# Other blocks for the second layer's steps of chunks 1 to 4, and for their flushes, in a two-layer graph attention kernel

### What does this kernel compute?

```python
# x [8192, 128] f32, adj [8192, 8192] int32, about 0.2% ones on average
def L0(x, adj, W, b, a):
    h = tanh(x @ W + b);  e = (h @ a)[:, 0]
    mask = adj > 0                       # and the rows of h with a sum other than 0
    w = where(mask, exp(e[None, :] - rowmax), 0)
    return (w / sum(w, 1)) @ (x @ W)
def L1(x, adj, W, a):
    h = x @ W
    e = leaky_relu((h @ a[:128])[:, None] + (h @ a[128:])[None, :], 0.01)
    return elu(softmax(where(adj > 0, e, -1e12), axis=1) @ h)
x = layernorm(x + L0(x, adj, ...))
x = layernorm(x + L1(x, adj, ...))
```

### What was edited?

The three tables get six rows: chunk 0, chunks 1, 2, 3 and 4, and chunk 5 and later. The rows of chunk 0 and of chunk 5 and later hold what chunk 0 and chunk 2 and later had. The look-up takes the last row by the length of the table.

```diff
-STEPS_VEC = (15, 16, 17, 18, 24, 25, 26, 27), (13, 14, 15, 16, 17, 18, 19, 20), (6, 6, 7, 8, 9, 9, 10, 11)
-STEPS_PE = (16, 17, 18, 19, 25, 26, 27, 28), (14, 15, 16, 17, 18, 19, 20, 21), (7, 8, 8, 9, 11, 11, 12, 13)
-FLUSH_VEC = (21, 30), (18, 22), (10, 14)
+STEPS_VEC = ((15, 16, 17, 18, 24, 25, 26, 27), (13, 14, 16, 17, 19, 21, 22, 24), (10, 11, 13, 14, 16, 18, 19, 20),
+             (9, 10, 11, 12, 14, 15, 16, 18), (7, 8, 9, 10, 12, 13, 14, 15), (6, 6, 7, 8, 9, 9, 10, 11))
+STEPS_PE = ((16, 17, 18, 19, 25, 26, 27, 28), (14, 15, 17, 18, 20, 22, 23, 25), (11, 12, 14, 15, 17, 19, 20, 21),
+            (10, 11, 12, 13, 16, 17, 18, 19), (8, 9, 10, 11, 14, 14, 15, 16), (7, 8, 8, 9, 11, 11, 12, 13))
+FLUSH_VEC = (21, 30), (19, 26), (16, 22), (14, 20), (12, 17), (10, 14)
...
         found = []
         for c in range(max(n // B - 3, 0), min(n // B, C - 1)):
-            at = times[min(c, 2)]
+            at = times[min(c, len(times) - 1)]
             found += [(c, s) for s in range(len(at)) if n == (c + 1) * B + at[s]]
         return found
```

### What did one profiled run look like?

One profiled execution on the slowest core, in us unless ns is written; L12 is line 12 of the kernel. 1 busy time (PEld: TensorE's weight loads), 2 busy tenths in 40 slices (PEclk: granted clock), 3 DMA queues, 4 the chain that ended last, 5 costly groups with the idle time before them and its releaser, 6 DMA issues.

```text
span 900.0 us, 24265 instructions; the slowest of 8 cores (889.2 to 900.0 us)
## 1 busy us (share of the span) xinstructions
PE 726.5 (81%) x10782; PEld 675.8 (75%) x10782; DVE 709.6 (79%) x1277; ACT 179.7 (20%) x394; POOL 231.8 (26%) x127
## 2 busy tenths in 40 slices
PE   7978969888878879787878968787887888787893
PEld 2667868777868778687877868787886878777873
DVE  0599768898786886978688697878779697878967
ACT  4669951010010101001010100101010010102025
POOL 0000013345123060602306060431506051240600
PEclk9999999998999999999999999999999999999997
DMA  8989999998999999999999999999999999999900
GB/s 263 340 278 305 337 340 345 317 338 264 296 334 337 313 341 337 336 324 332 319 316 337 325 335 324 334 341 330 342 317 343 335 337 323 339 342 332 327 3 24
DMA packets 44376, 279.11 MB, mean 310 GB/s; under 512 B 5232, under 2 KB 6640, under 8 KB 11760
## 3 DMA queue, kind: packets, MB, share of 16 engines
q1 hardware_dynamic: 43552, 277.43, 92.3%
q10 hardware_dynamic: 720, 0.13, 0.1%
HBM read 277.02 MB, written 0.52 MB: 308 GB/s over the span
## 4 chain that ended last, share of the span: by engine, by line
DVE 36%; DMA 28%; PE 26%; issue 6%; ACT 2%; POOL 1%; DVEq 0%; SPq 0%; ACTq 0%
DMA raw<-adj 27%; DVE masks L982 16%; PE psum L489 15%; PE psum L560 6%; DVE late L1127 6%; DVE late L1145 2%; DVE late L1096 2%; PE psum L408 2%; POOL late L1313 1%; DVE y L1014 1%; DVE stats L994 1%; ACT own L703 1%; PE psum L426 1%; DVE rows L987 1%; DVE late L1076 1%
## 5 line engine op out<-in xcount | busy, mean ns | idle before, releaser
L489 PE MATMUL psum<-rows,masks 128*128 128x129 f16 (+1 forms) x8192 | 529.8, 223 | 147.1 <-DVE masks L982 134.4
L489 PEld LDWEIGHTS psum<-rows,masks 128*128 128x128 bf16 x8192 | 497.3, 99 | 169.6 <-DVE masks L982 163.7
L982 DVE TENSOR_SCALAR masks<-raw,wg 128x2048 bf16<-128x2048 int32 (+1 forms) x250 | 342.1, 1379 | 74.2 <-DMA raw<-adj 63.9
L1313 POOL TENSOR_TENSOR late<-own,late 128x512 bf16<-128x512 fp8e4 x112 | 216.5, 1949 | 582.4 <-DVE late L1127 582.4
L560 PE MATMUL psum<-late 128*128 128x129 f16 x1792 | 122.5, 224 | 6.2 <-POOL late L1313 3.5
L1127 DVE SCALAR_TENSOR_TENSOR late<-es_bc,neg_ed,own 128x512 bf16<-128x512 f32 x112 | 114.3, 1036 | 4.8 <-PE psum L560 3.9
L560 PEld LDWEIGHTS psum<-late 128*128 128x128 bf16 x1792 | 111.8, 100 | 7.2 <-POOL late L1313 7.2
L715 ACT ACTIVATE staged<-psum 128x258 f32<-128x258 f32 (+1 forms) x30 | 11.4, 385 | 468.8 <-PE psum L489 468.8
L1145 DVE SCALAR_TENSOR_TENSOR late<-late,factors,psum 128x387 f32<-128x387 f32 (+1 forms) x112 | 46.4, 474 | 54.0 <-PE psum L560 54.0
L703 ACT ACTIVATE own<-masks 128x2048 fp8e4<-128x2048 bf16 x32 | 59.9, 1899 | 4.6 <-DVE masks L982 4.6
L1096 DVE SCALAR_TENSOR_TENSOR late<-h,weights,late 128x128 f16<-128x128 f32 x128 | 36.1, 345 | 0.6
(11 more groups left out here) (139 smaller groups left out, 372.8 us busy)
## 6 DMA issues: line engine op xcount, KB each, us to landing
raw<-adj SPq DMA_DIRECT2D x242, 1024.0 KB, 10.5
late<-adj SPq DMA_DIRECT2D x10, 1024.0 KB, 13.0
own<-xT SPq DMA_DIRECT2D x16, 256.0 KB, 8.2
x_in<-x SPq DMA_DIRECT2D x16, 256.0 KB, 11.0
raw<-adj SPq DMA_DIRECT2D x8, 256.0 KB, 5.5
masks<-adj SPq DMA_DIRECT2D x1, 1024.0 KB, 11.5
rows<-adj SPq DMA_DIRECT2D x1, 1024.0 KB, 13.9
out<-masks SPq DMA_DIRECT2D x1, 256.0 KB, 2.3
```

What stands on the lines that cost most here:

```text
L489: last = nc.tensor.matmul(psum[:, sum_bank(c, half), pair * DE:pair * DE + width], mask[:, t * CW + i * P:t * CW + (i + 1) * P], rows[:, b ...
L982: nc.vector.tensor_scalar(masks[:, n % MASKS, part], raw_block(n)[:, part], 0.0, mask_w[:, b:b + 1], ALU.is_gt, ALU.mult).then_inc(masks_r ...
L1313: nc.gpsimd.tensor_tensor(mask1(c, s, 1), own[:, half, c * CT + t], mask1(c, s, 0), ALU.subtract).then_inc(mask_d_ready, 1)
```

### What were the times without the change?

| | |
|---|---|
| time, median of 3 runs | 900.19 us |
| profiled execution, span | 900.0 us |
| spans of the eight cores | 889.2 to 900.0 us |
| TensorE matmul busy | 726.5 us (81%) |
| VectorE busy | 709.6 us (79%) |
| GpSimd busy | 231.8 us (26%) |
| DMA queue of the adjacency, share of 16 engines | 92.3% |
| read from HBM | 277.02 MB |
| chain that ended last | VectorE 36%, DMA 28%, TensorE 26% |

### Faster or slower?

New time over old: 0.9955, so close to no change.

The changed kernel took 897.27 us (median of 19 runs, 893.27 to 903.99) against 900.93 us of the kernel before on the same chips (19 runs). The ratio is 0.9955 with a 95% interval of 0.9939 to 0.997, so 4.1 us less on 900.93 us. The ratio is taken over the executions in which neither die ran slower than the other. A block has 32 matmuls on TensorE (two halves, two pairs, four tiles, two parts), as many as the trace has records, and not 64 as said above; no term of the prediction's sum used that count.

The account below looks back on a forecast made before the run. The adjacency's transfers were taken to bound the kernel, except at 205 to 240 us. Missing bytes (6 us) or DMA shares (5.4 us), plus perhaps half a microsecond, less some remaining crowd, gave 5.5 us: 894.7 us, between 890 and 899.

Parts of the forecast that it names:

- main mechanism: At 205 to 240 us, taking the flush and two of chunk 2's comparisons out of crowded blocks frees buffers sooner; 5.5 us.
- What bounds the stream: Almost everywhere after the start the adjacency's transfers bound the kernel, with DMA engines 1.00 busy at 337 GB/s.
- The low clock: TensorE starves at 210 to 215 us and returns at clock 0.52, so one block takes 3.65 us instead of 1.87.
- TensorE as busy without a gap: After its low-clock block, TensorE was said to run without a gap until about 240 us.
- The strongest way to the other side: Spread steps keep VectorE and TensorE near full in chunks 2 to 4, low clocks return; about 902 us.
- The size of the relief: At 205 to 240 us, missing bytes gave 6 us and DMA shares 5.4 us; 5.5 us was taken.
- the stream should no longer stall: TensorE's blocks cost 1.87 us, or 2.80 us with a step, under a transfer's 3.1 us, so stalls should end.
- chunks 3 and 4 giving half a microsecond more: Beyond the relief at 205 to 240 us, chunks 3 and 4 could give perhaps half a microsecond.

### Why was the prediction right?

The prediction gave 894.7 us with a range of 890 to 899, from a time before of 900.2 us. Measured were 897.27 us, 0.45% less than the kernel before (interval 0.3% to 0.61%). Direction, range and main mechanism held. One step of it failed, and the size of the relief was forecast from one core. The forecast change of 5.5 us against 4.1 us measured is the sum of two misses of opposite sign, and in part luck: the relief was larger (6.7 us), and a cost was left out (2.3 us). In what follows a landing is the moment at which a block's transfer is complete; times by landings are the mean of the eight cores of one execution. The steady row is the dense last row of the tables.

**Main cause, shown.** The gain is the removal of one crowd: chunk 1's eight steps, one to a block, followed at once by chunk 2's rows work, a flush, and chunk 2's eight steps in seven blocks. With the new places for chunks 1 and 2 alone, and chunks 3 and 4 left as they were, the kernel took 899.66 us against 902.69 us, a ratio of 0.996 (0.9936 to 0.9984) where the whole change has 0.9955. With chunks 3 and 4 alone it was slower than before (0.38%). By the landings, blocks 48 to 63 took 57.8 us before, 51.1 us after, and 51.3 us with chunks 1 and 2 alone. With chunk 2's steps only moved four blocks later, as dense as before, they took 55.0 us and the kernel was no faster (ratio 0.9993). How much of the crowd's cost is VectorE's work and how much TensorE's low clock wasn't separated.

**What bounds the stream, right.** Outside the crowd the transfers do. The prediction put them at 337 GB/s, the rate of one stretch of 15 us; 16 blocks that no dip touches take mostly 51.0 to 51.6 us, which is 325 to 329 GB/s of adjacency, with spread and with dense steps alike, so in these runs steps have no price of their own. Spreading paid only where the four buffers run out. How late VectorE takes a landed tile shows how near that is (mean of the cores, worst block): mostly 3.5 to 5 us in a steady chunk that loses nothing, 9.7 us at block 55 of the old crowd.

**The low clock, right as a part of the crowd.** Before, TensorE had 1.57 us of work in 5, came back at a granted clock of 0.52, and one block took 3.65 us instead of 1.87. After the change the clock of that core is 1.00 from 200 to 240 us. The Trainium skill, "TensorE: Matmul & The Clock Gate", section "What's actually happening", has 1.2 GHz for the idle clock and 2.4 GHz for the busy one; the 3.65 us against 1.87 us agree with that, as nearly a factor of two. The prediction also read TensorE as busy without a gap from there until about 240 us; its rows have 13.61 us of 15 at 225 to 240 us, and the trace has an idle 1.39 us there. The strongest way to the other side, that spread steps bring low clocks back and the kernel takes 902 us, showed at block 98 (below), and not as a whole: the mean clock over the eight cores at 200 to 220 us rose from 0.853 to 0.955, and over the whole execution from 0.967 to 0.972.

**The size of the relief, a little small.** The prediction took 5.5 us from the missing bytes and DMA shares of 205 to 240 us on core 6. By the landings blocks 48 to 63 became shorter by 5.4 us on that core, and by 6.7 us on the mean of the eight.

**The step that failed: "the stream should no longer stall", and chunks 3 and 4 giving half a microsecond more.** The step compared TensorE's work in a block, at most 2.80 us, with the 3.1 us of a transfer, and gave no cost to the order of VectorE's work, nor to the place where the spread rows end. They cost. With chunks 3 and 4 spread alone, the kernel took 906.64 us against 902.69 us, ratio 1.0038. A stall comes back in the first chunk on the steady row: 375 to 385 us at DMA shares of 0.76 and 0.58, 2.3 us by landings over blocks 96 to 127. It goes along with the place of the return: in chunk 3 when only chunks 1 and 2 are spread, in chunk 6 when chunk 5 is spread too (900.76 us against 902.69 us, a ratio of 0.9962, the gain as good as unchanged).

**Why the return costs: the late end shown by two runs, the way it works read from the traces.** The spread row of chunk 4 ends with a step behind block 96 and a flush at block 97, where VectorE also normalizes the next chunk. In the kernel before that flush stands at block 94; VectorE then makes the masks of blocks 95 to 97 in one go, and TensorE has work while VectorE normalizes. Core 6 in the kernel before, TensorE's block 98, VectorE's mask of block 100, and VectorE's first use of the chunk's projection, which TensorE makes behind block 99:

```profile
352.88 2.05 PE L489 MATMUL psum<-rows,masks 128*128 128x129 f16 x32 [0.82 <-DVE masks L982]
356.61 1.29 DVE L982 TENSOR_SCALAR masks<-raw,wg 128x2048 bf16<-128x2048 int32 x1 [1.57 <-DMA raw<-adj]
358.19 0.69 DVE L1046 TENSOR_REDUCE ed_top<-psum 128x1 f32<-128x512 f32 x1 [0.29 <-PE psum L530]
```

In the changed kernel, the last flush of chunk 4, the mask of block 98 behind it, TensorE's block 98, the masks of blocks 99 and 100, the use of the projection, and the mask of block 101:

```profile
345.12 1.63 DVE L1147 SCALAR_TENSOR_TENSOR late<-late,factors,psum 128x387 f32<-128x387 f32 x4
346.97 1.29 DVE L984 TENSOR_SCALAR masks<-raw,wg 128x2048 bf16<-128x2048 int32 x1 [0.22 <-DVE late L1147]
348.31 3.41 PE L491 MATMUL psum<-rows,masks 128*128 128x129 f16 x32 [3.33 <-DVE masks L984]
349.19 2.48 DVE L984 TENSOR_SCALAR masks<-raw,wg 128x2048 bf16<-128x2048 int32 x2
354.98 0.69 DVE L1048 TENSOR_REDUCE ed_top<-psum 128x1 f32<-128x512 f32 x1 [3.31 <-PE psum L532]
356.65 1.28 DVE L984 TENSOR_SCALAR masks<-raw,wg 128x2048 bf16<-128x2048 int32 x1
```

So it is not too much work that makes VectorE late at block 101. Normalizing and flush together leave TensorE without a mask for 3.33 us; it comes back at the low clock (granted 0.79 and 0.87 at 345 to 350 and 350 to 355 us), the projection is late, and VectorE itself sits idle for 3.31 us waiting for it, in place of 0.29 us. The old crowd began in the same way, with 3.43 us of idle TensorE in front of the block that took 3.65 us. The dense steps of chunk 5 add to that. The kernels side by side, means of the eight cores in us:

```
                                        before  early  changed  chunks   late
                                                end             3,4 only end
TensorE idle in front of block 98         1.1    1.3     3.3      3.8    3.2
block 98 on TensorE                       1.9    1.9     2.7      3.4    3.3
VectorE idle for the projection           0.3    0.9     2.7      3.8    3.7
mask of block 101 behind its landing      0.5    1.0     3.0      4.4    3.8
mask of block 107 behind its landing      3.5    5.0     7.4      8.4    8.6
blocks 96 to 127, more than before        0      1.2     2.3      4.5    4.3
```

The late end is the kernel before with only chunk 4's last step and last flush moved to where the changed kernel has them: it took 904.46 us against 901.58 us, ratio 1.0027. The early end is the changed kernel with only the end of chunk 4 up to two blocks earlier: it took 894.38 us against 901.58 us, ratio 0.9917. The loss needs both, the lateness at block 101 and the dense steps behind it: with chunk 5 spread as well, the mask of block 101 is just as late (3.1 us), but that of block 107 only 0.1 us, and blocks 96 to 111 lose nothing (51.1 us). Elsewhere the way differs: with chunks 1 and 2 alone spread, the return in chunk 3 costs about 2 us (53.7 us for blocks 64 to 79, against 51.6 us in the changed kernel), though there the block in the same place takes 1.9 us on every core and VectorE waits only 1.2 us for the projection. What the two places share is that VectorE is over 2 us late when the dense steps begin.

**What fell, and what stays open.** I had first blamed GpSimd, whose first subtraction in chunk 5 takes 6.45 us on six cores of the changed kernel. With it one block earlier it took 2.07 us, and the dip stayed; with the early end of chunk 4 it was still 6.45 us on three cores, and the dip was half as large. What was left of it lay on those three (104.6 us for blocks 96 to 127, 102.0 us on the other five), which were also later at block 101. One more block without a step in chunk 5 changed nothing measurable. Whether the late step or the late flush does the harm, and how much of it is the low clock, wasn't tried apart. Open too is the size of what the early end gives: 3.4 us by the two ratios, whose intervals just touch (0.9895 to 0.994 and 0.9939 to 0.997), but only 1.4 us by the landings of one execution each.

### What carries over to other kernels?

Where the stream of transfers bounded this kernel, side work cost nothing until the landed buffers were used up. So look for the few places where the consumer's arrears come near the depth of the buffers, move work out of those, and leave the others; here 6.7 us were in one place, and spreading two more chunks gave nothing by itself. A work sum for each engine and block doesn't find the rest: look in the order of the work for the longest time in which one engine gets nothing from another. When side work is stretched, look at what its last piece then meets: one step and one flush that reach into the next chunk's preparation left TensorE without a mask for 3.2 us and cost 0.27%. Measure the stream by landings and not by when its consumer starts, as the latter mixes lateness with loss.

### What did the runs show of the hardware?

The same GpSimd subtraction (128x512) takes 1.10 us when VectorE is quiet, and 2.08, 3.40, 5.26, 6.45 and in one run 7.65 us beside it, among other lengths. VectorE's comparison takes 0.74 us alone and often 1.58 us beside a subtraction. The first subtraction of chunk 5 in the changed kernel, 6.45 us on core 6, begins at 363.33 us and spans three masks, two comparisons and most of a third, which VectorE runs without a gap:

```profile
362.51 1.41 DVE L1129 SCALAR_TENSOR_TENSOR late<-es_bc,neg_ed,own 128x512 bf16<-128x512 f32 x2
363.84 1.28 DVE L984 TENSOR_SCALAR masks<-raw,wg 128x2048 bf16<-128x2048 int32 x1
365.04 0.74 DVE L1129 SCALAR_TENSOR_TENSOR late<-es_bc,neg_ed,own 128x512 bf16<-128x512 f32 x1
365.70 1.28 DVE L984 TENSOR_SCALAR masks<-raw,wg 128x2048 bf16<-128x2048 int32 x1
366.89 0.74 DVE L1129 SCALAR_TENSOR_TENSOR late<-es_bc,neg_ed,own 128x512 bf16<-128x512 f32 x1
367.56 1.28 DVE L984 TENSOR_SCALAR masks<-raw,wg 128x2048 bf16<-128x2048 int32 x1
370.99 1.47 DVE L1129 SCALAR_TENSOR_TENSOR late<-es_bc,neg_ed,own 128x512 bf16<-128x512 f32 x1 [2.15 <-PE psum L562]
```

It ends at about 369.8 us, 0.9 us into VectorE's first gap. The Trainium skill, "SBUF — State Buffer", section "Who interferes with whom", says that a VectorE instruction with two SBUF inputs contends with a GpSimd instruction that reads SBUF, and that the ports they share are an exclusive lock; the trace agrees for the pair (1.58 us against 0.74 us for the comparison), and shows besides that GpSimd can wait through a whole run of VectorE's instructions, not just one.
